# Statistics of the FFN's hidden layer on VectorE, normalization of x on ScalarE, and new orders of work on every engine

## What was changed

The hidden layer's mean and variance come from VectorE's statistics operation on gelu (two halves of 512 for each tile of tokens); ScalarE no longer accumulates gelu or squares it. ScalarE normalizes x, as `x * rstd + (-mean * rstd)`. GpSimd computes the small terms, and adds the mean's term to the residual, so VectorE adds the projection in one pass. GpSimd fills the key stack at the start. The mask matmul of `sa` is made in two parts of 64 rows of output. The three probability buffers go round over batches and not from 0 in each. All lists of operations have new orders; TensorE's, in place of one period repeated, has a first part, a period used twice, and a last part written out.

```diff
+            def normalize(b):                       # ScalarE
+                if b > 0:
+                    act.wait_ge(*at(b - 1, xt_done, 1))
+                act.wait_ge(*at(b, rstd_ready, 1))
+                for t in range(NT):
+                    last = s.activation(xn[:, t], x_in[:, b % 2, t], ACT.Identity, bias=nmr[:, t:t + 1],
+                                        scale=rstd[:, t:t + 1])
+                last.then_inc(*sig(xn_ready))
...
-                s.activation(gel[:, t], slot[b, "fc", t][:].rearrange("p a n -> p (a n)"), ACT.Gelu,
-                             accum_out=gsum[:, 0, t:t + 1]).then_inc(*sig(gelu_ready))
-            def square(b, t):
...
-                s.activation(squares[:, t % 2], gel[:, t], ACT.Square, accum_out=gsum[:, 1, t:t + 1]).then_inc(*sig(square_ready))
+                s.activation(gel[:, t], slot[b, "fc", t][:].rearrange("p a n -> p (a n)"), ACT.Gelu).then_inc(
+                    *sig(gelu_ready))
...
+            def hidden_statistics(b, t):            # VectorE
...
+                v.bn_stats(bn6h[:, t, 0], gel[:, t, 0:L])
+                v.bn_stats(bn6h[:, t, 1], gel[:, t, L:HID]).then_inc(*sig(hidden_step))
+                if t == NT - 1:
...
+                    for i in range(NT):
+                        last = v.bn_aggr(mv2[:, i], bn6h[:, i])
+                    last.then_inc(*sig(hidden_step))
...
                 v.scalar_tensor_tensor(out=y_ffn[:, b % 2, t], in0=slot[b, "proj", t][:, 0:D], scalar=rs2[:, t:t + 1],
                                        in1=res[:, t], op0=ALU.mult, op1=ALU.add).then_inc(*sig(proj_added))
-                wait(dve, b, proj_added, t + 1)
-                v.scalar_tensor_tensor(out=y_ffn[:, b % 2, t], in0=csum[:, 0], scalar=nrm2[:, t:t + 1],
-                                       in1=y_ffn[:, b % 2, t], op0=ALU.mult, op1=ALU.add).then_inc(*sig(ffn_ready))
...
+            def add_mean(b):                        # GpSimd
...
+                g.tensor_tensor(nrm2[:], mean2[:], rstd2[:], ALU.mult).then_inc(*sig(mean_step))
...
+                g.tensor_tensor(mean_term[:], csum[:, 0:1, :].broadcast_to([P, NT, D]),
+                                nrm2[:].unsqueeze(2).broadcast_to([P, NT, D]), ALU.mult).then_inc(*sig(mean_step))
...
+                g.tensor_tensor(res[:], res[:], mean_term[:], ALU.add).then_inc(*sig(mean_added))
...
+            def fill_stacks():                      # GpSimd, was VectorE's first operation
+                for i in range(2):
+                    step(g.memset(k_stack[:, i].bitcast(u32), MAX_UNIT_PAIR))
+                    g.memset(k_stack[:, i, :, 0:W].bitcast(u32), 0).then_inc(stacks_filled, 1)
...
                     for u in range(2):              # TensorE, "sa"
                         rows = slice(u * W, (u + 1) * W)
-                        mm(ps[:, u], onehot[rows, 0:2].rearrange("p a q -> p (a q)"),
-                           mask_q[rows, 1 if n == 0 else 0].rearrange("p u k -> p (u k)"), start=True, stop=False)
+                        for a in range(2):
+                            mm(ps[a * W:(a + 1) * W, u], onehot[rows, a],
+                               mask_q[rows, 1 if n == 0 else 0].rearrange("p u k -> p (u k)"), start=True, stop=False)
```

The core of the new orders, TensorE's period before and after (batch offset, job, number), and the start of the load queue:

```diff
-        PERIOD = [(0, "gt", 0), (0, "gt", 1), (0, "mt", 0), (-1, "pv", 5), (1, "qk", 0), (0, "gt", 2), (1, "qk", 1),
-                  (-1, "pv", 6), (-1, "ct", 0), (0, "gt", 3), (0, "st", 0), (-1, "pv", 7), (1, "v", 0), (0, "st", 1),
-                  (0, "st", 2), (-2, "wo", 3), (0, "proj", 0), (1, "fc", 0), (0, "pv", 0), (1, "fc", 1), (1, "sa", 0),
-                  (0, "st", 3), (0, "pv", 1), (1, "sa", 1), (0, "proj", 1), (0, "st", 4), (0, "pv", 2), (1, "sa", 2),
-                  (1, "fc", 2), (0, "pv", 3), (1, "sa", 3), (-1, "wo", 0), (1, "fc", 3), (0, "st", 5), (-1, "ct", 1),
-                  (0, "proj", 2), (1, "sa", 4), (0, "proj", 3), (0, "st", 6), (1, "sa", 5), (0, "pv", 4), (0, "st", 7),
-                  (-1, "wo", 1), (1, "sa", 6), (1, "sa", 7), (-1, "wo", 2), (2, "xt", 0)]
+        PERIOD = [(3, "st", 0), (2, "pv", 6), (4, "fc", 0), (2, "ct", 0), (4, "fc", 1), (4, "fc", 2), (4, "fc", 3),
+                  (2, "pv", 7), (3, "st", 1), (4, "v", 0), (3, "proj", 0), (3, "st", 2), (3, "proj", 1), (4, "sa", 0),
+                  (3, "pv", 0), (3, "st", 3), (4, "sa", 1), (4, "sa", 2), (3, "pv", 1), (3, "proj", 2), (4, "sa", 3),
+                  (3, "st", 4), (2, "wo", 0), (4, "sa", 4), (3, "pv", 2), (4, "sa", 5), (5, "xt", 0), (3, "st", 5),
+                  (3, "proj", 3), (2, "ct", 1), (4, "sa", 6), (4, "sa", 7), (4, "gt", 0), (3, "pv", 3), (5, "qk", 0),
+                  (4, "mt", 0), (3, "st", 6), (3, "pv", 4), (4, "gt", 1), (3, "pv", 5), (3, "st", 7), (5, "qk", 1),
+                  (2, "wo", 1), (4, "gt", 2), (4, "gt", 3), (2, "wo", 2), (2, "wo", 3)]
...
             load_ffn(1)
+            load_x(1)
+            load_stack(0, 0, 0)
```

More of the change, by code:

```diff
@@ new lines, in _ @@
+            load_x(3)
+            load_stack(2, 0, 1)
+            load_stack(2, 1, 0)
+            load_stack(2, 1, 1)
+            store(0, 0)
+            shift_values(2, 0)
+            shift_values(2, 1)
+            load_maxima(2)
+            load_stack(3, 0, 0)
+            store(0, 1)
+            load_x(4)
+            load_stack(3, 0, 1)
+            store(0, 2)
+            store(0, 3)
+            load_stack(3, 1, 0)
+            load_stack(3, 1, 1)
+            store(1, 0)
+            shift_values(3, 0)
@@ new lines, in _ @@
+            shift_values(3, 1)
+            load_maxima(3)
+            load_stack(4, 0, 0)
+            store(1, 1)
+            load_x(5)
+            for p in range(2):
+                load_stack(p + 4, 0, 1)
+                store(p + 1, 2)
+                store(p + 1, 3)
+                load_stack(p + 4, 1, 0)
+                load_stack(p + 4, 1, 1)
+                store(p + 2, 0)
+                shift_values(p + 4, 0)
+                shift_values(p + 4, 1)
+                load_maxima(p + 4)
+                load_stack(p + 5, 0, 0)
+                store(p + 2, 1)
+                load_next_x(p + 5)
@@ new lines, in _ @@
+            load_stack(6, 0, 1)
+            store(3, 2)
+            store(3, 3)
+            load_stack(6, 1, 0)
+            load_stack(6, 1, 1)
+            store(4, 0)
+            shift_values(6, 0)
+            shift_values(6, 1)
+            load_maxima(6)
+            load_stack(7, 0, 0)
+            store(4, 1)
+            load_x(8)
+            load_stack(7, 0, 1)
+            store(4, 2)
+            store(4, 3)
+            load_stack(7, 1, 0)
+            load_stack(7, 1, 1)
+            store(5, 0)
@@ L464, in _ @@
             constants()
+            pads()
             token_rstd(0)
-            pads()
             masks()
[L468 to L479, removed]
+            fill_stacks()
@@ new lines, in _ @@
+            token_rstd(1)
+            residual(0)
+            lower_part(0, 0)
+            hidden_moments(0)
+            hidden_rstd(0)
+            add_mean(0)
+            lower_part(0, 1)
+            token_rstd(2)
+            lower_part(0, 2)
+            lower_part(0, 3)
+            lower_part(0, 4)
+            lower_part(0, 5)
+            residual(1)
+            lower_part(0, 6)
+            lower_part(0, 7)
+            lower_part(1, 0)
+            hidden_moments(1)
+            hidden_rstd(1)
@@ new lines, in _ @@
+            add_mean(1)
+            lower_part(1, 1)
+            token_rstd(3)
+            lower_part(1, 2)
+            lower_part(1, 3)
+            lower_part(1, 4)
+            lower_part(1, 5)
+            residual(2)
+            for p in range(3):
+                lower_part(p + 1, 6)
+                lower_part(p + 1, 7)
+                lower_part(p + 2, 0)
+                hidden_moments(p + 2)
+                hidden_rstd(p + 2)
+                add_mean(p + 2)
+                lower_part(p + 2, 1)
+                token_rstd(p + 4)
+                lower_part(p + 2, 2)
+                lower_part(p + 2, 3)
+                lower_part(p + 2, 4)
+                lower_part(p + 2, 5)
+                residual(p + 3)
@@ new lines, in _ @@
+            lower_part(4, 6)
+            lower_part(4, 7)
+            lower_part(5, 0)
+            hidden_moments(5)
+            hidden_rstd(5)
+            add_mean(5)
+            lower_part(5, 1)
+            token_rstd(7)
+            lower_part(5, 2)
+            lower_part(5, 3)
+            lower_part(5, 4)
+            lower_part(5, 5)
+            residual(6)
+            lower_part(5, 6)
+            lower_part(5, 7)
+            lower_part(6, 0)
+            hidden_moments(6)
+            hidden_rstd(6)
@@ new lines, in _ @@
+            add_mean(6)
+            lower_part(6, 1)
+            lower_part(6, 2)
+            lower_part(6, 3)
+            lower_part(6, 4)
+            lower_part(6, 5)
+            hidden_moments(7)
+            residual(7)
+            lower_part(6, 6)
```

(284 more changed lines are left out.)

571 lines of the change are left out of this document (334 added, 237 removed), and 43 rows, old and new, of tables (FIRST, LAST).

## What the kernel has to compute

```python
xn = layernorm(x)
# attention: softmax over the 64 latest keys
q, k, v = heads(xn @ Wq), heads(xn @ Wk), heads(xn @ Wv)
attn = softmax(where(invalid, -inf, q . k_window / 4))
a = (attn . v_window) @ Wo
# FFN: T(W) = sign(W) where |W| > half the mean of |W|, else 0
h = gelu(xn @ T(W_fc).T)                     # 8 x 512 x 1024
h = (h - mean(h)) / sqrt(var(h) + 1e-5) * ln_w + ln_b
out = x + a + h @ T(W_proj).T
```

## The kernel as it stood

| what | value |
|---|---|
| median time | 441.36 us |
| the profiled execution, its span | 440.41 us, 438.6 us |
| busy, share of the span: TensorE, VectorE, ScalarE, GpSimd | 88%, 80%, 75%, 42% |
| ScalarE, squares of gelu (L528) | 32 x 1066 ns |
| ScalarE, gelu (L516), 16 of 32 in four periods | mean 1025 ns, and 194 ns to read the sum |
| ScalarE, table loads in four periods (L516, L538) | 8 + 8, 1283 ns each |
| VectorE, second pass of the projection (L730) | 32 x 1093 ns |
| VectorE, statistics of x, 256 elements (L646) | 32 x 411 ns |
| VectorE, normalization of x (L660), 16 of 32 | mean 405 ns |
| VectorE, memset of the key stack at the start (L763) | 7.74 us |
| GpSimd, one pass over 128 x 1024 (L423, L429) | 2.53 us, 2.15 us |

### One profiled run, no edit

How to read it: one execution, slowest core, us unless ns; L and a number is a source line. 1 busy time by engine, 2 the same in 40 slices (tenths; PEclk the granted TensorE clock), 3 DMA queues, 4 the chain that set the end, 5 groups by cost and what they waited for, 6 DMA issues and landing times.

```text
span 438.6 us, 13237 instructions
## 1 busy us (share of the span) xinstructions
PE 387.7 (88%) x5692; PEld 266.4 (61%) x5692; DVE 348.8 (80%) x679; ACT 327.2 (75%) x407; POOL 182.5 (42%) x110
## 2 busy tenths in 40 slices
PE   0389699799999999899989999899989998898885
PEld 0236256466656677467656677567755766666674
DVE  7977687597887799589968899689958997669864
ACT  2234179868896788778897789778896889779861
POOL 2700003546163262437154344427244716335851
PEclk9999799999998999999999999999999999999999
DMA  7119207900392009700591029400880049001002
GB/s 272 63 42 121 67 3 99 141 3 1 67 120 57 14 29 129 124 13 17 91 150 24 13 58 128 95 13 28 119 133 16 1 92 120 22 13 50 16 31 67
DMA packets 30682, 29.19 MB, mean 67 GB/s; under 512 B 5664, under 2 KB 29280, under 8 KB 30624
## 3 DMA queue, kind: packets, MB, share of 16 engines
q1 hardware_dynamic: 30624, 28.35, 39.0%
HBM read 7.35 MB, written 4.19 MB: 26 GB/s over the span
## 4 chain that ended last, share of the span: by engine, by line
PE 37%; DVE 21%; SPq 17%; DMA 16%; issue 5%; ACT 3%; POOL 1%; POOLq 0%; DVEq 0%; ACTq 0%
SPq L330 12%; DMA x_in<-in_x 10%; PE small L1049 9%; PE big L989 7%; DMA k_stack<-qk_split 6%; DVE negmax L691 5%; PE big L963 3%; PE small L1060 3%; SPq L345 3%; PE big L1008 3%; PE big L1002 3%; DVE y_bufs L730 3%; PE small L1076 2%; DVE g_lo L685 2%; DVE ctxn L741 2%
## 5 line engine op out<-in xcount | busy, mean ns | idle before, releaser
L429 POOL TENSOR_TENSOR p_parts<-probs,p_parts 128x1024 f16<-128x1024 f32 x64 | 137.1, 2154 | 93.3 <-ACT p_parts L539 93.3
L538 ACT ACTIVATE probs<-big,exp_scale 128x1024 f32<-128x1024 f32 x64 | 71.5, 1117 | 29.9 <-PE big L1032 29.8
L691 DVE TENSOR_REDUCE negmax<-big 128x8 f32<-128x1024 f32 x64 | 77.1, 1221 | 7.6 <-PE big L1008 6.7
L539 ACT ACTIVATE p_parts<-big,exp_scale 128x1024 f16<-128x1024 f32 x64 | 71.5, 1117 | 0.0
L1049 PE MATMUL small<-proj_t,g_hi 128*128 128x256 f16 x256 | 59.2, 278 | 0.2 <-DVE ctxn L741 0.2
L1049 PE MATMUL small<-proj_t,g_lo 128*128 128x256 f16 x256 | 58.8, 276 | 0.0
L989 PE MATMUL big<-fc_t,xt_hi 128*128 128x512 f16 x128 | 49.8, 389 | 3.0 <-DVE negmax L691 2.8
L989 PE MATMUL big<-fc_t,xt_lo 128*128 128x512 f16 x128 | 49.5, 387 | 0.0
L516 ACT ACTIVATE gel<-big 128x1024 f32<-128x1024 f32 x32 | 32.7, 1024 | 20.9 <-PE big L989 20.2
L685 DVE SCALAR_TENSOR_TENSOR g_lo<-big,lnw_s,g_hi 128x512 f16<-128x512 f32 x64 | 44.9, 742 | 0.1
L553 ACT ACTIVATE g_hi<-big,lnw_s 128x512 f16<-128x512 f32 x64 | 39.6, 690 | 2.4 <-PE big L1039 2.3
(11 more groups left out here) (130 smaller groups left out, 833.5 us busy)
## 6 DMA issues: line engine op xcount, KB each, us to landing
q_stack<-qk_split SPq DMA_DIRECT2D x48, 128.0 KB, 4.7
k_stack<-qk_split SPq DMA_DIRECT2D x48, 128.0 KB, 7.5
x_in<-in_x SPq DMA_DIRECT2D x8, 512.0 KB, 9.3
out<-y_bufs SPq DMA_DIRECT2D x32, 128.0 KB, 1.8
v_odd<-v_even SPq DMA_DIRECT2D x16, 132.0 KB, 4.8
v_odd<-v_even SPq DMA_DIRECT2D x16, 99.0 KB, 4.7
gel<-in_w_fc SPq DMA_DIRECT2D x1, 1024.0 KB, 7.1
y_bufs<-in_w_proj SPq DMA_DIRECT2D x1, 1024.0 KB, 8.9
```

The costliest lines, as they stand in the source:

```text
L429: g.tensor_tensor(p_lo[:, j % PB], probs[:, j % PB], p_hi[:, j % PB], ALU.subtract).then_inc(*sig(p_lo_ready))
L538: s.activation(probs[:, j % PB].rearrange("p i (u q) -> p u i q", u=2), st, ACT.Exp, scale=exp_scale[:, 0:1]).then_inc(*sig(exp_ready))
L539: s.activation(p_hi[:, j % PB].rearrange("p i (u q) -> p u i q", u=2), st, ACT.Exp, scale=exp_scale[:, 0:1]).then_inc(*sig(p_hi_ready))
L691: v.tensor_reduce(negmax[:, :, j], slot[b, "sa", j][:].rearrange("p a (u k) -> p (a u) k", k=P), AX.X, ALU.max, negate=True).then_inc(*sig ...
```

## Measured

New time over old: 0.9039, so faster.

The changed kernel takes 398.15 us (median of 4 runs, 397.85 to 400.03); the kernel before took 441.36 us beside it (median of 3 runs; a fourth, of 447.28 us, fell in a slower state and is left out). The ratio is 0.9039, 95% interval 0.8975 to 0.9102: faster by 9.6%; by the medians the gain is 43.2 us.

What follows compares the result with a forecast made beforehand. The prediction took TensorE to bound the kernel in the middle of the run and summed 441 - 4 (steady orders) - 4 (mask) - 9 (start) - 3 (end) = 421 us, range 408 to 434.

Steps and rivals of the forecast that it cites:

- Direction and the bound: Middle of the run: TensorE bounds the kernel, busy 46.6 of 48 us; chance 0.88 that the change is faster.
- mostly lands off the path: Middle of the run: what the change does to VectorE and ScalarE hardly counts, as TensorE bounds; VectorE busy 40.3 of 48 us.
- GpSimd's two extra passes: GpSimd, per batch: two added passes over 1024 elements, some 5 us, with GpSimd staying far from full.
- about even: VectorE, per batch: losing the projection's second pass and gaining eight statistics of 512 elements roughly cancel.
- can give back: Steady periods: new orders recover only TensorE's slack of 1 to 2 us per 48 us, about 4 us in the whole run.
- 4 for the mask: Score jobs on TensorE: keeping tile shape 64 x 64 removes 0.1 us from each of 64 jobs, about 6 us, counted as 4.
- The ends: First 40 us and last 63 us of the run: 9 us gained at the start, 3 us by the new order at the end.
- One number under the start: Start of the run: the first batch's FFN matmuls were said to begin only at 50.7 us.
- three moves that the forecast counted: Start: key stack memset off VectorE, FFN weight made ternary earlier, second x not queued behind the stacks; together 9 us.
- The rival: GpSimd's extra passes delay lower parts of the probabilities; TensorE waits, eight periods grow 4 us each, near 455 us; slower: 0.06.

## Afterwards

### Why the prediction was wrong

**The main cause.** The change is faster because TensorE, whose own matmuls set the period, shows no wait any more in the middle of the run, and that takes the new orders and the relief of VectorE together. The new division of work alone (statistics and one pass of the projection on VectorE, normalization on ScalarE, the mean's term on GpSimd), in the old orders, took 432.96 us (8.6 us gained); with the score mask's new tile shape as well 431.67 us; the new orders, memset place and mask with the old division took 438.01 us (3.9 us gained); all together take 398.15 us (43.2 us gained). The two halves sum to 14 us if each is taken by itself (10 + 4, the mask counted in both), so 29 us exist only in both.

TensorE's waits from 136 to 328 us show how: in the kernel before 5.3 of 6.8 us were for the transfer that builds the k stack; with the new orders and the old division none was listed for it, but 9.9 us for VectorE's score maxima; with both, none at all. The middle of the run, from the first transposed scores of the first batch to those of the last, took 333.1 us before, 324.6 with the new division alone, 335.8 with the new orders and the old division, and 303.2 with both.

**Direction and the bound.** It was right that the kernel would be faster and that TensorE bounds it. In the changed kernel it is busy 48.00 of 48 us, so as far as the profile shows nothing but a saving in its own work shortens the period further.

**The step that failed: work taken off VectorE "mostly lands off the path".** That came from an average over the old orders, VectorE busy 40 of 48 us. In the old orders the division alone gained no more than 8.6 us; under the new orders the step fails. With the old operations in the new orders VectorE was busy 22.59 us of a stretch of 23, between the projection and the end of the score maxima; score maxima came late, and TensorE waited 9.9 us for them in 192 us. The kernel before did not show this: there the stretch with the four projections and five of the eight maxima had VectorE busy 19.03 of 26 us. With the projection's second pass put back on VectorE, and GpSimd's two passes for it taken out, the changed kernel took 415.24 us, 17.1 more. The forecast had priced GpSimd's two extra passes as a risk, and the pass that they replace at nothing, as made good by the statistics.

**The statistics, which the change is named for first, matter little.** With ScalarE's sums of gelu and squares in place of VectorE's statistics, and all the rest kept, the kernel took 403.16 us: the statistics operation is worth 5.0 us, hardly any of it in the steady period (44.83 against 44.75 us). The forecast took the second pass and the statistics as about even for VectorE: 35.0 us of second passes went and 43.4 us of statistics came. VectorE's whole busy time fell all the same, from 348.8 to 321.2 us, 7.7 of it the memset; its equal share of 48 us hides that, since more of a batch passes in 48 us now.

**The second failed step: the steady orders "can give back" about 4 us.** The middle of the run gained 29.9 us, where the forecast had 8: 4 for the orders and 4 for the mask. It took TensorE's idle time, 1 to 2 us in 48, for all that the orders could gain, and counted 4 us where that makes 8 to 16 over eight periods. With the mask in one part as before, and everything else of the change, the period was 45.72 us, against about 47.8: 2.1 us of slack. The middle took that kernel 309.5 us, against 333.1 before: 23.6 us, where the forecast had 4 for the orders. The busy time counts the modelled end of a matmul, and so hides short waits. Two other places had more slack than the steady periods. From the transposed scores of the seventh batch to those of the last it took 44.0 us and takes 38.3. And in batches 1 and 2 TensorE was busy 39.69 and 44.95 of 48 us in the windows from 40 and from 88 us, where its granted clock was 0.91 and 0.96; now it is 45.90 and 47.69, at 0.96 and 1.00. Over the whole run the granted clock was 0.984 before and is 0.996 now; an estimate from these is that at most 5.4 us of the gain are the clock's (0.016 of 438.6 us less 0.004 of 396.0). The Trainium skill, "Perfetto Trace Analysis", section "Identifying the Most-Contended Engine", says that the matmul busy share is a poor measure of how near TensorE is to its limit, and names the busy share of weight loads, beside the rate of arithmetic, as a better one. The traces fit that: matmul busy rose from 46.55 to 48.00 us of 48, 3%, weight loads from 32.72 to 34.68, 6%, and the period fell by 6%.

**Right mechanism, wrong size: the mask.** The forecast took 0.1 us off each of 64 jobs, since the mask no longer changes the tile shape, and counted 4 of these 6 us. Put back to one part in the changed kernel the mask costs 7.4 us, since a score job also leads straight into another one at times, which saves 0.2 us instead of 0.1 (0.67 us from the start of one to the next before, 0.46 now). In the old orders the same edit gained 2.9 us (438.61 us): time saved on a bounding engine counts in full only where it has no waits. The Trainium skill, "TensorEngine Tiling (Array Packing)", section "Tiling Modes", says that a change of tiling mode drains TensorE. The traces fit that: the score matmuls, whose own tile is 48 x 64, began 0.32 us after a 64 x 128 mask and begin 0.24 or 0.22 us after a 64 x 64 one.

**The ends.** The start gained 10.4 us (9 forecast), the end 2.3 us (3 forecast). The nearness at the start is in part luck: with the new orders, loads and memset place but the old division it gained 5.8 us, so 4.6 us came with the division, which the forecast did not count there. One number under the start was misread: the FFN matmuls listed at 50.7 us were the third of batch 0's four jobs, since the chain follows only what was waited for; the first job began at 39.9 us, and begins at 24.8 now. How the three moves that the forecast counted (memset, ternary weight, second x) share the start's gain was not tried.

**The rival.** The way to slower was that GpSimd's extra passes, between two lower parts of the probabilities, make TensorE wait, near 455 us. They cost nothing that shows: GpSimd was busy 27.10 us of 48, and TensorE had no wait for it there.

**What stays open.** Of the 40 us that the old division costs in the new orders (438.01 against 398.15), the second pass explains 17.1 us and the sums 5.0; the rest, x normalized on VectorE among it, and the interplay, were not taken apart. TensorE's lower clock is a part of it: 0.968 on average with the old division against 0.996, by an estimate from these at most 12.4 us (0.032 of 435.9 us less 0.004 of 396.0). The old operations stood in the new orders where engines had gaps, without a search for the best place, so 438 us may not be the least. Which part of the orders matters, and what in them ended the wait for the k stack, was not isolated either: the earlier load of x alone, in the old orders, gave 441.74 us, no change.

### What to carry to other kernels

Read an engine's load in the stretch where the bounding engine depends on it, not over a period, and read it again under the new order: 81% on average (38.77 of 48 us, with the old operations in the new orders) hid a stretch at 98%, and in the old order the projections lay in a stretch at 73% (19.03 of 26 us). Parts of a change that are worth 4 and 10 us alone can be worth 43 together, because time freed on one engine is eaten by the next wait until the last one is gone; so neither a single part tried alone nor a sum of parts measures such a change. When GpSimd works beside it, move passes with two operands in SBUF (the memory that holds the kernel's tiles) off VectorE.

### What the runs showed of the hardware

A VectorE pass over 128 x 256 with two operands in SBUF takes 0.48 us alone and up to 2.24 us in the same run. Of the 32 such passes with the second pass back on VectorE, 18 took 0.80 us or more; each of them began while GpSimd was in a pass over 128 x 1024, and ended 0.28 us after it. The other 14, of 0.48 us, began outside one, and a GpSimd pass that began after them did not stretch them. The kernel before shows the same split, 18 and 14. The first pass of the projection, with one operand in PSUM (where TensorE's results stand), has no such spread, though 12 of its 32 began inside such a GpSimd pass. Both lines of the changed kernel with the second pass back on VectorE (engine, operation, tiles, count, least, median and longest ns, first and last start):

```profile
L1048 DVE SCALAR_TENSOR_TENSOR y_bufs<-small,rs,res x32: 467/483/485, 71.7 to 396.8; 128x256 f32<-128x256 f32 x32
```

```profile
L1051 DVE SCALAR_TENSOR_TENSOR y_bufs<-csum,nrm,y_bufs x32: 483/798/2244, 72.2 to 397.3; 128x256 f32<-128x256 f32 x32
```

In the kernel before, 32 such second passes had a mean of 1.09 us. The Trainium skill, "SBUF — State Buffer", section "Who interferes with whom", says that a VectorE instruction with two SBUF inputs contends with a GpSimd instruction that reads SBUF, and that one with at most one such input, outside the two-port modes, doesn't; the rows agree with both.
